# VectorE takes statistics of unit pairs and forms no units; ScalarE forms five units in four groups

**Trace summary.** One profiled execution on the slowest core, in us unless ns is written; L12 is line 12 of the kernel. 1 busy time (PEld: TensorE's weight loads), 2 busy tenths in 40 slices (PEclk: granted clock), 3 DMA queues, 4 the chain that ended last, 5 costly groups with the idle time before them and its releaser, 6 DMA issues.

```text
span 2771.5 us, 77249 instructions
## 1 busy us (share of the span) xinstructions
PE 2595.4 (94%) x19467; PEld 2305.8 (83%) x19809; DVE 2624.2 (95%) x10653; ACT 2667.8 (96%) x18147; POOL 2577.3 (93%) x7022
## 2 busy tenths in 40 slices
PE   5779999999999999999999999999999999999978
PEld 4569988888888888888888888888888888888867
DVE  6869999999999999999999999999999999999988
ACT  6879999999999999999999999999999999999966
POOL 3589999999999999999999999999999999999932
PEclk9989999999999999999999999999999999999989
DMA  3410000000000000000000000000000000000012
GB/s 93 108 40 10 10 10 7 10 10 10 10 8 8 11 10 10 8 8 11 10 10 9 8 10 11 10 9 7 10 10 11 9 7 10 11 10 22 2 43 66
DMA packets 96271, 47.79 MB, mean 17 GB/s; under 512 B 30672, under 2 KB 95824, under 8 KB 95824
## 3 DMA queue, kind: packets, MB, share of 16 engines
q1 hardware_dynamic: 95824, 42.83, 5.7%
HBM read 23.93 MB, written 10.49 MB: 12 GB/s over the span
## 4 chain that ended last, share of the span: by engine, by line
POOL 88%; PE 5%; ACT 3%; DVE 1%; DMA 1%; issue 1%; SPq 0%; DVEq 0%; POOLq 0%
POOL ARENA L391 88%; PE PS L824 3%; ACT ARENA L444 2%; DMA ARENA<-in_adj 1%; PE PS L935 1%; ACT ARENA L559 0%; DVE NM L592 0%; DVE ARENA L610 0%; PE PS L859 0%; ACT ARENA L466 0%; POOL ARENA L362 0%; SPq L268 0%; ACT PB L467 0%; PE PS L860 0%; DMA MRAW<-in_nodemask 0%
## 5 line engine op out<-in xcount | busy, mean ns | idle before, releaser
L391 POOL TENSOR_SCALAR ARENA<-NAS,PBS 128x128 f32<-128x128 f32 x6912 | 2460.2, 377 | 0.0
L698 DVE SCALAR_TENSOR_TENSOR ARENA<-PS,W,ARENA 128x128 f32<-128x128 f32 x8064 | 2176.6, 333 | 0.0
L517 ACT ACTIVATE JUNK<-PS 128x128 bf16<-128x128 f32 x8192 | 2163.8, 351 | 4.7 <-PE PS L899 4.6
L899 PE MATMUL PS<-NW2C,ARENA 128*128 128x128 f32 x14848 | 2008.2, 276 | 14.5 <-POOL ARENA L391 9.6
L517 ACT ACTIVATION_READ_ACCUMULATOR JUNK<-PS 128x1 f32 x8192 | 2009.4, 282 | 0.0
L899 PEld LDWEIGHTS PS<-NW2C,ARENA 128*128 128x128 f32 x14848 | 1903.9, 192 | 113.1 <-issue 75.3
L890 PE MATMUL PS<-AROWS,SEL 128*128 128x512 bf16 x1706 | 648.0, 380 | 4.5 <-DVE ARENA L698 4.2
L899 PEld LDWEIGHTS PS<-W2C,ARENA 128*128 128x128 f32 x1536 | 250.4, 189 | 203.0 <-issue 189.4
L899 PE MATMUL PS<-W2C,ARENA 128*128 128x128 f32 x1536 | 330.0, 297 | 71.5 <-POOL ARENA L391 29.3
L503 ACT ACTIVATE ARENA<-NAS,PBS 128x128 f32<-128x128 f32 x768 | 353.1, 462 | 0.4 <-POOL ARENA L362 0.4
L890 PEld LDWEIGHTS PS<-AROWS,SEL 128*128 128x128 bf16 x2048 | 204.0, 100 | 19.0 <-DVE ARENA L698 10.7
(11 more groups left out here) (85 smaller groups left out, 845.9 us busy)
## 6 DMA issues: line engine op xcount, KB each, us to landing
ARENA<-in_adj SPq DMA_DIRECT2D x32, 256.0 KB, 3.9
a_scratch<-ARENA SPq DMA_DIRECT2D x16, 384.0 KB, 3.5
AROWS<-a_scratch SPq DMA_DIRECT2D x64, 96.0 KB, 2.1
X<-in_x SPq DMA_DIRECT2D x16, 256.0 KB, 4.0
PBS<-PB SPq DMA_DIRECT2D x64, 64.0 KB, 1.8
NAS<-NA SPq DMA_DIRECT2D x64, 64.0 KB, 1.9
ADJS<-in_adj SPq DMA_DIRECT2D x64, 64.0 KB, 2.1
out_x<-X SPq DMA_DIRECT2D x16, 256.0 KB, 2.4
```

The lines of the kernel that those rows point to most:

```text
L391: ins = nc.gpsimd.tensor_scalar(HID[:, slot(k), u, :], NAS[:, gslot(k), :], PBS[:, gslot(k), j:j + 1], -BIG, ALU.min, ALU.max)
L517: ins = nc.scalar.activation(JUNK[:, b % (BANKS // 2), u, :], PS[:, b, u * P:u * P + P], ACT.Square, accum_out=VAR[:, slot(k), i:i + 1])
L698: ins = nc.vector.scalar_tensor_tensor(out=part, in0=z, scalar=W[:, pslot(k), w:w + 1], in1=part, op0=ALU.mult, op1=ALU.add)
L899: ins = nc.tensor.matmul(PS[:, b, u * P:u * P + P], HID[:, slot(k), q * QUAD + u, :], W2C[:] if q * QUAD + u in on_act(k) else NW2C[:], st ...
```

**Old kernel.**

| | value |
|---|---|
| median of three runs | 2753.09 us (2750.18 to 2774.16) |
| profiled execution, own time | 2773.26 us |
| profiled execution, span | 2771.5 us |
| granted clock of TensorE | 0.993 |
| PE busy | 2595.4 us (94%) |
| DVE busy | 2624.2 us (95%) |
| ACT busy | 2667.8 us (96%) |
| POOL busy | 2577.3 us (93%) |
| chain that ended last | POOL 88%, PE 5%, ACT 3% |
| from 600 to 1400 us: PE, DVE, ACT, POOL busy | 772.17, 777.82, 800.00, 800.00 us |

**Computes.**

```python
h = relu(layernorm(x))
hi = einsum('bsh,hk->bsk', h, W1[:H]);  hj = einsum('bsh,hk->bsk', h, W1[H:])
hid = relu(hi[:, :, None, :] + hj[:, None, :, :] + b1)      # 64 x 128 x 128 x 128
y = einsum('bijk,kl->bijl', hid, W2) + b2
y = (y - mean(y)) * rsqrt(var(y) + 1e-5) * gamma + beta     # over l
x = x + einsum('bij,bijh->bih', adj, y)
```

**Change tried.** DVE forms no units any more. In three of four pairs it takes the statistics of units 0 and 1 of the pair's first group in one `bn_stats` over the two interleaved units, which stands between the reciprocal and the weights of the pair before; ACT squares the other 14 units of such a pair (all 16 in the fourth) and its squares of the first quad of the pair come third instead of first. `bn_stats` leaves three values for each of the two interleaved halves, the third of them the sum of squares about the mean; VAR has room for the three, and ACT's squares write the third place. ACT forms one, one, one and two units in four groups (five instead of three), the second formations of a pair behind the square root. DVE's sums of the quad before are ordered anew around the statistics.

```diff
-ON_ACT = ((0,), (0,), (0,), ())
-ON_DVE = ((), (1,), (), (0,))
+ON_ACT = ((0,), (0,), (0,), (0, 1))
+PAIR_STATS = (True, True, True, False)
...
-        VAR = sb("VAR", [P, RING, UG]); STD = sb("STD", [P, 2, 2 * UG])
+        VAR = sb("VAR", [P, RING * UG, 3]); STD = sb("STD", [P, 2, 2 * UG])
...
+        def paired(k):
+            return PAIR_STATS[(HEAD + k) // 2 % len(PAIR_STATS)]
...
-                for u in range(len(on_act(k)) + len(on_dve(k)), UG):
+                for u in range(len(on_act(k)), UG):
...
-                nc.scalar.activation(STD[:, pslot(k)], VAR[:, s:s + 2, :].rearrange("p g u -> p (g u)"), ACT.Sqrt,
+                nc.scalar.activation(STD[:, pslot(k)], VAR[:, s * UG:(s + 2) * UG, 2], ACT.Sqrt,
...
-                for e in range(2):
-                    for q in range(2):
-                        squares(group_at(it, k + e), k + e, q)
+                squares(group_at(it, k), k, 1, range(QUAD))
+                squares(group_at(it, k + 1), k + 1, 0, range(QUAD))
+                act.wait_ge(pair_stats, stats_before(group_at(it, k) // 2 + 1))
+                squares(group_at(it, k), k, 0, range(2 * paired(k), QUAD))
+                squares(group_at(it, k + 1), k + 1, 1, range(QUAD))
                 if more:
-                    act_hidden(group_at(it, k + RING), k + RING)
+                    act_hidden(group_at(it, k + RING), k + RING, on_act(k + RING)[:1])
                 deviation(it * (BODY // 2) + (HEAD + k) // 2, k)
                 if more:
-                    act_hidden(group_at(it, k + RING + 1), k + RING + 1)
+                    act_hidden(group_at(it, k + RING), k + RING, on_act(k + RING)[1:])
+                    act_hidden(group_at(it, k + RING + 1), k + RING + 1, on_act(k + RING + 1))
...
-            def hidden(g, k):
-                dve.wait_ge(staged[gslot(k)], turn(g, k) * 48 + 48)
-                for u in on_dve(k):
-                    j = first_unit(k) + u
-                    nc.vector.tensor_tensor(HID[:, slot(k), u, :], PBS[:, gslot(k), j:j + 1].broadcast_to([P, P]),
-                                            NAS[:, gslot(k), :], ALU.min).then_inc(hid_ready, 1)
+            def unit_pair_stats(g, k):
+                dve.wait_ge(z_ready, 2 * g + 1)
+                nc.vector.bn_stats(VAR[:, slot(k) * UG:slot(k) * UG + 2, :].rearrange("p u w -> p (u w)"),
+                                   PS[:, bank_at(k, 0), 0:2 * P].rearrange("p (u l) -> p l u", u=2)).then_inc(pair_stats, 1)
...
                 if later:
                     sums(before, k - 1, 1, (0,))
                 inverse(m, k)
                 if later:
-                    sums(before, k - 1, 1, (1, 2))
+                    sums(before, k - 1, 1, (1,) if fill else (1, 2))
+                if fill:
+                    unit_pair_stats(group_at(it, k + 2), k + 2)
                 weights(m, k)
                 if later:
-                    sums(before, k - 1, 1, (3,))
+                    sums(before, k - 1, 1, (2, 3) if fill else (3,))
                 dve.wait_ge(weight_ready, m + 1)
                 sums(g, k, 0)
-                if k + 1 + RING < BODY or not isinstance(it, int) or it < ITERS - 1:
-                    hidden(group_at(it, k + 1 + RING), k + 1 + RING)
                 sums(g, k, 1)
```

More of the change, by code:

```diff
@@ L96, in gnn_stack @@
         GAMR = sb("GAMR", [P, P])
-        RAMP = sb("RAMP", [P, P // (CYCLE * UG), 3]); SENT = sb("SENT", [P, 1])
+        RAMP = sb("RAMP", [P, GPG + P // (CYCLE * UG)]); SENT = sb("SENT", [P, 1])
         DIAGE = sb("DIAGE", [P, P])
@@ L173, in on_act, with formed, stats_before @@
             return ON_ACT[(HEAD + k) % CYCLE]
[L175 to L181, removed]
+        def paired(k):
+            return PAIR_STATS[(HEAD + k) // 2 % len(PAIR_STATS)]
+        def formed(g):
+            return sum(len(ON_ACT[i % CYCLE]) for i in range(g + 1))
+        def stats_before(m):
+            return sum(PAIR_STATS[i % len(PAIR_STATS)] for i in range(m))
         def gslot(k):
@@ L225, in gnn_stack @@
         staged = [sem(f"staged{b}") for b in range(GRING)]
-        hid_ready = sem("hid_ready"); pool_hid = sem("pool_hid"); act_hid = sem("act_hid"); z_ready = sem("z_ready")
+        pair_stats = sem("pair_stats"); pool_hid = sem("pool_hid"); act_hid = sem("act_hid"); z_ready = sem("z_ready")
         squared = sem("squared"); std_ready = sem("std_ready"); rstd_ready = sem("rstd_ready")
@@ L342, in _ @@
             pool.wait_ge(const_step, 3)
-            nc.gpsimd.affine_select(out=RAMP[:], in_=RAMP[:], compare_op=ALU.not_equal, fill=0.0, base=0,
-                                    pattern=[[-CYCLE * UG, P // (CYCLE * UG)], [-UG, 3]],
-                                    channel_multiplier=1).then_inc(pool_const, 1)
+            nc.gpsimd.affine_select(out=RAMP[:, 0:GPG], in_=RAMP[:, 0:GPG], compare_op=ALU.not_equal, fill=0.0, base=0,
+                                    pattern=[[-UG, GPG]], channel_multiplier=1).then_inc(pool_const, 1)
+            nc.gpsimd.affine_select(out=RAMP[:, GPG:], in_=RAMP[:, GPG:], compare_op=ALU.not_equal, fill=0.0,
+                                    base=-((CYCLE - 1) * UG + 1),
+                                    pattern=[[-CYCLE * UG, P // (CYCLE * UG)]], channel_multiplier=1).then_inc(pool_const, 1)
             nc.gpsimd.affine_select(out=IDENT[:], in_=IDENT[:], compare_op=ALU.not_equal, fill=1.0, base=0,
@@ L446, in norm_relu @@
                 ins.then_inc(L.h, 1)
-            act.wait_ge(pool_const, 3)
+            act.wait_ge(pool_const, 4)
             def keep_adjt(n, c, k):
@@ L496, in _, with act_hidden @@
             act.wait_ge(ab_ready, CHUNKS)
-            def act_hidden(g, k):
+            def act_hidden(g, k, units):
                 if first_unit(k) == 0:
                     act.wait_ge(staged[gslot(k)], turn(g, k) * 48 + 48)
-                for u in on_act(k):
+                for u in units:
                     j = first_unit(k) + u
@@ L508, in deviation, with squares @@
                 act.wait_ge(squared, 4 * m + 4)
-                nc.scalar.activation(STD[:, pslot(k)], VAR[:, s:s + 2, :].rearrange("p g u -> p (g u)"), ACT.Sqrt,
+                nc.scalar.activation(STD[:, pslot(k)], VAR[:, s * UG:(s + 2) * UG, 2], ACT.Sqrt,
                                      bias=EPSC[:, 0:1], scale=1.0 / P).then_inc(std_ready, 1)
-            def squares(g, k, q):
+            def squares(g, k, q, units):
                 act.wait_ge(z_ready, 2 * g + (q + 1))
                 b = bank_at(k, q)
-                for u in range(QUAD):
+                for u in units:
                     i = q * QUAD + u
                     ins = nc.scalar.activation(JUNK[:, b % (BANKS // 2), u, :], PS[:, b, u * P:u * P + P],
-                                               ACT.Square, accum_out=VAR[:, slot(k), i:i + 1])
+                                               ACT.Square, accum_out=VAR[:, slot(k) * UG + i, 2:3])
                 ins.then_inc(squared, 1)
@@ L522, in act_pair @@
                 more = k + RING < BODY or not isinstance(it, int) or it < ITERS - 1
-                for e in range(2):
-                    for q in range(2):
-                        squares(group_at(it, k + e), k + e, q)
+                squares(group_at(it, k), k, 1, range(QUAD))
[3 more added lines that the diff above has]
+                squares(group_at(it, k + 1), k + 1, 1, range(QUAD))
                 if more:
-                    act_hidden(group_at(it, k + RING), k + RING)
+                    act_hidden(group_at(it, k + RING), k + RING, on_act(k + RING)[:1])
                 deviation(it * (BODY // 2) + (HEAD + k) // 2, k)
                 if more:
-                    act_hidden(group_at(it, k + RING + 1), k + RING + 1)
+                    act_hidden(group_at(it, k + RING), k + RING, on_act(k + RING)[1:])
+                    act_hidden(group_at(it, k + RING + 1), k + RING + 1, on_act(k + RING + 1))
             for g in range(SLOTS):
-                act_hidden(g, g - HEAD)
+                act_hidden(g, g - HEAD, on_act(g - HEAD))
             act.wait_ge(a_part2, CHUNKS)
             for g in range(SLOTS, RING):
-                act_hidden(g, g - HEAD)
+                act_hidden(g, g - HEAD, on_act(g - HEAD))
             for k in range(-HEAD, 0, 2):
@@ L640, in constants @@
                 nc.vector.tensor_reduce(MEANS[:, 1:2], B2R[:], AX.X, ALU.add)
-                dve.wait_ge(pool_const, 3)
-                nc.vector.tensor_reduce(SENT[:], RAMP[:].rearrange("p a b -> p (a b)"), AX.X, ALU.min)
+                dve.wait_ge(pool_const, 4)
+                nc.vector.tensor_reduce(SENT[:], RAMP[:], AX.X, ALU.min)
                 nc.vector.tensor_copy(MROW[:], MRAW[:])
@@ L711, in pair @@
                 before = group_at(it, k - 1)
+                fill = (k + 2 < BODY or it < ITERS - 1) and paired(k + 2)
                 if later:
@@ L730, in _ @@
             dve.wait_ge(ab_ready, CHUNKS)
-            for g in range(SLOTS):
```

(7 more changed lines are left out.)

**After the run.** Run time went up by 1.8%.

| | before | changed |
|---|---|---|
| median of the paired comparison | 2763.62 us (2750.18 to 2776.76, 4 runs) | 2814.41 us (2803.22 to 2819.03, 4 runs) |
| ratio, 95% interval | 1 | 1.0178 [1.0109, 1.0247] |
| profiled execution, span | 2771.5 us | 2801.5 us |
| granted clock of TensorE | 0.993 | 0.991 |
| PE, DVE busy | 2595.4, 2624.2 us | 2567.7, 2639.9 us |

The kernel became slower by 1.8%, where 1% faster was the centre of the forecast. The unchanged kernel's own runs lie between 2747.75 and 2779.82 us over all comparisons and its profiled execution (2773.26 us) near the upper end, while the profiled execution of the changed kernel (2803.22 us) is the shortest of its four. So the two traces differ by 30 us where the medians differ by 51; what sets the runs of one kernel apart is not shown.

What follows compares the result with a forecast made beforehand. The prediction took POOL to bound the middle loop at 4.81 us a pair, then DVE at 4.75: 512 x (4.75 - 4.81), 31 us less, of which some 7 us were taken off for waits, giving 2729 us, range 2702 to 2768.

Steps and rivals of the forecast that it cites:

- That POOL was the limit, and that DVE's formations slowed it: Middle loop: POOL bounds at 4.81 us a pair; without DVE's formations, about 0.1 us each, 4.71, 51 us less in all.
- That DVE would become the limit at 4.75 us a pair: Middle loop: DVE's 4.66 us, less 0.20 for a formation, plus 0.29 for three quarters of a statistics pass.
- That 7 us cover the waits between the four nearly full engines: Middle loop: some 7 us taken off the 31 us gain for waits between the engines.
- The way named for a slower end: Middle loop: statistics pass costs 0.5 us, ACT's waiting squares delay PE; 4.87 us a pair, 2784 us; slower had chance 0.14.

**Why the prediction was wrong.**

**That POOL was the limit, and that DVE's formations slowed it: held.** The prediction read from POOL's timeline that one DVE formation with two SBUF operands costs POOL about 0.1 us, and that POOL would need 4.71 us a pair instead of 4.81. In the changed kernel its step is 0.344 us, 4.64 us for the 13.5 formations of a pair, and the longest of its formations between 1400 and 1500 us lasted 403 ns where it had been 564 ns. In the kernel before, with DVE's formations left out, the step is 0.346 us as well. The Trainium skill, page "SBUF — State Buffer", section "Who interferes with whom", says that a VectorE instruction with two SBUF inputs contends with a GpSimd instruction that reads SBUF; the trace agrees, with 199 ns between the longest and the median formation before.

**That DVE would become the limit at 4.75 us a pair: its work was nearly right, its part was not.** The statistics pass was estimated at 0.38 us and stepped 0.34 us. With passes in all pairs, more than in the change, DVE needs 4.725 us and is the limit (800 us of the middle loop: busy 798.80). In the changed kernel no engine is: its chain of waits is 41% DVE, 31% PE and 25% ACT, and a pair took 4.851 us.

**That 7 us cover the waits between the four nearly full engines: this step failed.** The middle loop took 4.851 us a pair where DVE's work, with even one pass more, allows 4.725: the term was not 7 but about 512 x 0.126 = 65 us or more. The prediction added up the work of each engine and left ACT out because it got lighter. As a sum of work that was right: from the 4.749 us that ACT needs with 16 squares and 1.5 formations a pair (the kernel before without DVE's formations, chain 100% ACT), less 1.5 squares of 0.25 us and plus one formation of 0.29 us, I estimate 4.66 us a pair in the changed kernel. What it left out is when ACT delivers. The change made ACT's pairs uneven: 14 squares in three pairs, 16 in the fourth, just where DVE has least to do. PSUM holds two pairs, and the late square root comes back over DVE's sums and PE's next banks to ACT: DVE idled 0.58 us before that reciprocal and PE 0.83 us before its next bank. Over the whole span DVE idled 82.3 us before its reciprocals, against 76.1 us in the kernel before; the prediction had taken that idle time as room to be filled.

**The main cause, by its number:** the two squares in every fourth pair that stayed on ACT. With these also moved to DVE's statistics the kernel took 2737.13 us, ratio 0.9938 [0.9917, 0.9958] to before, against 2814.41 us and 1.0178 [1.0109, 1.0247] with them. Step by step, from 2737.13 us: two squares in four pairs put back on ACT, their results unused, and divided between two pairs, give 2771.26 us; both put in one pair, 2790.21 us. So 19 us of these 53 are the burst. The other 34 us are not ACT's sum of work, which by the estimate above stays below DVE's 4.725 us; the divided squares stood in the pairs that also have three formations, so the load was still uneven, and what the 34 us consist of stays open. The changed kernel, where DVE besides skips its pass for that pair, took 2814.41 us, but the intervals of these last two ratios (1.0134 and 1.0178) overlap, and their traces lie only 9 us apart (2792.2 and 2801.5 us), so the last step is not settled.

**The way named for a slower end** (the pass costs 0.5 us and ACT's squares, waiting for it, pass the delay on) gave a time, 2784 us, not far from the measured one, but by a mechanism that did not occur: the pass took 0.34 us, and no wait of ACT for it is among the waits from 600 to 2200 us. Its 4.87 us a pair were also more than its terms give: 4.66 - 0.20 + 0.75 x 0.5 is 4.84 us, and the rest is not said.

**What was ruled out:** DVE's added work (one more pass in four pairs made the kernel 77 us faster); DVE's schedule in the pair without a pass (with passes in all pairs and two unused squares on ACT in one of four the time was 2790.21 us, so at most the last 24 us can be its doing); the number of formations beside the 16 squares (the pair of 16 squares moved by one place, with three formations between two square roots instead of two: 2800.89 us, and 4.855 against 4.851 us a pair). That DVE frees the bank late is unlikely as the cause, but not ruled out: freeing it before statistics and weights gave 2825.06 us, and also moved these two later.

**What stays open:** what the new order of ACT's and DVE's work costs. Sixteen squares in a pair are not slow by themselves: the kernel before without DVE's formations has them in every pair and takes 4.749 us. In the new order ACT begins a pair with the second bank, so it waits until PE has written two: in the changed kernel it waited for PE 43 times from 600 to 2200 us, 11.8 us in all, where the kernel before shows no such wait. Not tried: ACT's old order of squares, beginning with the pair's first quad. ACT and DVE could then read one PSUM bank at the same time. The Trainium skill, page "PSUM — Partial Sum Buffer", section "PSUM bank collisions raise a hardware error", treats such a meeting as an error; no run here shows it.

**What to carry to other kernels.**

When the limit is taken away, the gain ends at the next engine, so that engine's time must be had as a number before a sum is made; a busy share of 100% on two engines says only that both may be close. The quickest way to that number is to leave the suspected cost out altogether: the chain of waits then names the next limit. But the largest sum of work is only a lower bound. Here it was at most 4.725 us a pair and the kernel took 4.851, as the engines hand work to each other through a buffer of two steps. There work is balanced per step, not on average: a split of three in four leaves the fourth step to hold up the others.

**What the runs showed of the hardware.**

- One DVE formation with two SBUF operands (step 0.20 us) costs the POOL formations beside it about 0.13 us (POOL's mean is 377 ns before and 367 ns in the changed kernel, with 13.5 of them to one of DVE), and a single one up to 0.2 us. In the changed kernel the statistics over 256 interleaved PSUM elements and the sums with one SBUF operand did not: POOL stepped 0.344 us through 54 formations beside them.
- The duration of ACT's square with its accumulated sum is no cost: it is 0.28 us behind a wait and grows by about 0.01 us with each square that follows without one, to 0.53 us in the kernel before without DVE's formations, while the step stays 0.25 us. Its mean thus tells how rarely ACT waited: 465 ns where ACT was the limit, 334 ns in the kernel before, 294 ns where DVE was (all 600 to 2200 us), and 297 ns with the two unused squares spread, where the chain was 83% ACT.
- Statistics of two units in one pass cost DVE 0.34 us and spare ACT two squares, 0.50 us.
